# A two-layer perceiver on one core: layer 1 with x held by batch, pairs made by transposes, statistics counted where x is written

**Profiler page.** The page is one execution under the profiler, slowest core; times in us unless marked ns, Lnnn a source line. Parts: engine busy times, 40 slices in busy tenths (PEclk is TensorE's granted clock), DMA queues, the critical chain, the costliest instruction groups (busy, mean ns, idle before and its releaser), DMA issues. The chain is left out here.

```text
span 1955.5 us, 57759 instructions
## 1 busy us (share of the span) xinstructions
PE 1397.7 (71%) x21186; PEld 1052.1 (54%) x21186; DVE 1248.4 (64%) x3896; ACT 988.8 (51%) x2628; POOL 608.5 (31%) x622
## 2 busy tenths in 40 slices
PE   3888888888677368986599986886318843079890
PEld 2666666666555343443379954554116632079890
DVE  5899898998577955665535546445118967456562
ACT  3888888887364245662235414665115642045450
POOL 2455454543111033321330060110015510560606
PEclk7999999999688678996799997998759975589995
DMA  6233232320101200002211115341470223132323
GB/s 145 56 79 82 73 86 70 85 71 13 20 2 68 94 1 1 1 1 76 74 42 47 43 44 115 109 150 48 87 171 2 43 44 89 38 91 63 95 58 87
DMA packets 155516, 125.47 MB, mean 64 GB/s; under 512 B 18568, under 2 KB 145360, under 8 KB 155344
## 3 DMA queue, kind: packets, MB, share of 16 engines
q1 hardware_dynamic: 149200, 110.43, 21.6%
q0 software_dynamic: 6144, 12.60, 2.2%
HBM read 90.46 MB, written 32.54 MB: 63 GB/s over the span
## 5 line engine op out<-in xcount | busy, mean ns | idle before, releaser
L469 ACT ACTIVATE a_prob<-a_prob,a_bias 128x256 f32<-128x256 f32 x512 | 252.8, 496 | 16.0 <-DVE a_score_l L552 15.9
L532 DVE CUSTOM_DVE_ANT_0 a_prob<-a_pS,a_mask_f 128x256 f32<-128x256 f32 x512 | 186.2, 420 | 32.0 <-PE a_pS L658 21.3
L433 POOL TENSOR_TENSOR a_spreader<-a_share,a_qmask 128x512 f32<-128x512 f32 x64 | 65.8, 1048 | 195.2 <-DVE a_share L569 195.2
L426 POOL TENSOR_SCALAR a_mask_f<-a_mask_i 128x1028 f32<-128x1028 int32 x32 | 118.9, 3716 | 5.1 <-issue 2.5
L658 PE MATMUL a_pS<-a_ctxT,a_q_heads 32*32 32x256 f32 x4096 | 99.1, 396 | 26.0 <-ACT a_ctxT L456 13.3
L2065 POOL DMA_INDIRECT f_rows<-f_slots_out,f_slot x64 | 62.5, 976 | 126.1 <-issue 72.0
L669 PE MATMUL a_pA<-ident,a_prob 128*128 128x128 f32 x512 | 95.8, 310 | 4.8 <-ACT a_probT L478 4.1
L469 ACT ACTIVATION_READ_ACCUMULATOR a_prob<-a_prob,a_bias 128x1 f32 x512 | 96.5, 188 | 0.0
L669 PEld LDWEIGHTS a_pA<-ident,a_prob 128*128 128x128 f32 x512 | 71.6, 208 | 44.9 <-issue 43.9
L559 DVE COPY a_probT<-a_pB 128x512 f32<-128x512 f32 x128 | 88.0, 688 | 5.9 <-PE a_pB L673 5.9
L2863 PE MATMUL d_pS<-d_kx,d_qx 128*32 128x128 f32 x1024 | 36.8, 285 | 72.6 <-POOL d_kx L2730 70.4
(11 more groups left out here) (533 smaller groups left out, 4138.3 us busy)
## 6 DMA issues: line engine op xcount, KB each, us to landing
a_mask_i<-in_mask_Bx1xSxS_ik SPq DMA_DIRECT2D x128, 128.5 KB, 4.0
a_ctx_n<-in_ctx SPq DMA_DIRECT2D x32, 512.0 KB, 4.0
c_ctx_n<-in_ctx SPq DMA_DIRECT2D x32, 512.0 KB, 3.5
f_slots_in<-zero SPq DMA_DIRECT2D x20, 256.0 KB, 3.2
f_rows<-f_slots_in SPq DMA_DIRECT2D x80, 64.0 KB
f_slots_out<-f_res SPq DMA_DIRECT2D x80, 64.0 KB, 1.6
e_slots_in<-zero SPq DMA_DIRECT2D x10, 256.0 KB, 3.0
e_rows<-e_slots_in SPq DMA_DIRECT2D x40, 64.0 KB, 1.8
```

What stands on the lines that cost most here:

```text
L426: nc.gpsimd.tensor_scalar(mask_f[:, s, :, :], mask_i[:, o, :, :], 0.0, MASKED, ALU.is_equal, ALU.mult).then_inc(maskf_ready, 1)
L433: last = nc.gpsimd.tensor_tensor(spreader[:, w, :, :], bcast(share[:, s, w, :], 2, S), bcast(qmask[:, :], 1, BG), ALU.mult)
L469: last = nc.scalar.activation(prob[:, s, b, g, :], prob[:, s, b, g, :], ACT.Exp, bias=bias[:, s, m:m + 1], scale=SCALE, accum_out=total[:, ...
L532: last = nc.vector.tensor_tensor_reduce(prob[:, s, b, g, :], pS[:, g, e, :], mask_f[:, s, b, 0:KC * P], 1.0, LOWEST, ALU.add, ALU.max, top ...
```

**Old kernel.**

| what | us |
|---|---|
| median of three runs | 1956.23 (1956.03 to 1959.64) |
| the profiled execution's own time | 1957.28 |
| its span in the profile | 1955.5 |
| PE, DVE, ACT, POOL busy in the span | 1397.7, 1248.4, 988.8, 608.5 |

**Task.**

```python
q, k, v = query @ Wq.T + bq, key @ Wk.T + bk, value @ Wv.T + bv      # cross-attention, 257 context rows
scores = where(mask, -1e9, (q @ k.T) / sqrt(128))
out = softmax(scores) @ v
...
Q = (x @ Wq.T).reshape(16, b, s, 8)      # self-attention; a plain reshape of (b, s, 128),
K = (x @ Wk.T).reshape(16, b, s, 8)      # so a "head" takes 8 batches, and a "batch" of a head
V = (x @ Wv.T).reshape(16, b, s, 8)      # two rows of x, as 32 positions of 8 features
out = (softmax(Q @ K.T) @ V).reshape(b, s, 128)
y = out + x
return (y - mean(y, (1, 2))) / sqrt(var(y, (1, 2)) + eps)            # over a whole batch
...
scores = softmax(x @ gate_w.T)           # feed-forward: 8 experts, the best 2 of each row
sel = top_k(scores + expert_bias, 2)
out += w2[e].T @ (silu(w1[e] @ row) * (w3[e] @ row)),  row = x * its score
```

**Change tried.** Statistics of x are counted by `count_rows` at the place where each part writes its last values of x, and `layernorm` no longer does so except at the start; it now works in one part instead of two. In layer 1, x goes to DRAM once and comes back with the batch on partitions and the row on tiles. Cross-attention's product with Wv is made after the loop, for all tiles, and half of each tile's context transposes stand later in PE's order. Self-attention's q, k and v are one product of 384 columns for each row, and their pairs are made by 96 transposes on PE with copies by ACT and DVE; its output returns by 32 transposes. Copies that staged q and k on ACT are gone, and the copy `d_shares` is ACT's instead of DVE's. The norm over a batch needs only one partition's values. Cross-attention's weights are loaded at the kernel's start, and the experts' weights in the block of `route`.

```diff
+def load_early(sp, env):
+
+    i = env.i
+    sp.dma_start(env.router[:, 0:8], i["L0_ffn_router_w"]).then_inc(env.router_here, 16)
+    sp.dma_start(env.wq[:, :], i["L1_xattn_Wq"]).then_inc(env.xattn_here, 16)
+    sp.dma_start(env.wk[:, :], i["L1_xattn_Wk"]).then_inc(env.xattn_here, 16)
+    sp.dma_start(env.wv[:, :], i["L1_xattn_Wv"]).then_inc(env.xattn_here, 16)
+    sp.dma_start(env.bq[:, :], i["L1_xattn_bq"].unsqueeze(1)).then_inc(env.xattn_here, 16)
+    sp.dma_start(env.bk[:, :], i["L1_xattn_bk"].unsqueeze(1)).then_inc(env.xattn_here, 16)
+    sp.dma_start(env.bv[:, :], i["L1_xattn_bv"].partition_broadcast(P)).then_inc(env.xattn_here, 16)
+    sp.dma_start(env.left[:, :], i["ctx_1024"][:, 2 * P, :]).then_inc(env.xattn_here, 16)
+
+
+def count_rows(nc, env, tiles):
+
+    for t in tiles:
+        nc.vector.bn_stats(env.stats[:, bass.ds(t, 1), :, :].rearrange("p t a b -> p (t a b)"),
+                           env.x[:, bass.ds(t, 1), :].rearrange("p t d -> p (t d)")).then_inc(env.counted, 1)
...
+            if arrivals is not None:
+                for h in range(PARTS):
                     dve.wait_ge(arrivals[h], 16)
-                for t in range(h * PT, (h + 1) * PT):
-                    st.then(nc.vector.bn_stats(stats[:, t, :, :].rearrange("p a b -> p (a b)"), x[:, t, :]))
-
...
-            statistics(0)
-            moments(0)
-            statistics(1)
...
+                    count_rows(nc, env, range(h * PT, (h + 1) * PT))
+            dve.wait_ge(env.counted, env.counts)
+            even, odd = stats[:, :, 0, :], stats[:, :, 1, :]
+            st.then(nc.vector.tensor_tensor(apart[:, :], even[:, :, 1], odd[:, :, 1], ALU.subtract))
+            st.then(nc.vector.tensor_tensor(square[:, :], even[:, :, 2], odd[:, :, 2], ALU.add)).wait()
+            st.then(nc.vector.scalar_tensor_tensor(apart[:, :], apart[:, :], D / 4.0, apart[:, :], ALU.mult, ALU.mult))
+            st.then(nc.vector.tensor_tensor(mean[:, :], even[:, :, 1], odd[:, :, 1], ALU.add)).wait()
+            nc.vector.tensor_tensor(square[:, :], square[:, :], apart[:, :], ALU.add).then_inc(square_ready, 1)
+            st.then(nc.vector.tensor_scalar(mean[:, :], mean[:, :], 0.5, None, ALU.mult))
+            dve.wait_ge(std_ready, 1)
+            st.then(nc.vector.reciprocal(rstd[:, :], std[:, :])).wait()
+            nc.vector.scalar_tensor_tensor(shift[:, :], mean[:, :], -1.0, rstd[:, :], ALU.mult, ALU.mult).then_inc(rstd_ready, 1)
+            for n in range(NB):
+                for t in range(n * GRP, n * GRP + (LAST if by_act(n) else GRP)):
+                    last = nc.vector.tensor_scalar(xln[:, t, :], x[:, t, :], mean[:, t:t + 1], rstd[:, t:t + 1], ALU.subtract, ALU.mult)
+                last.then_inc(normal_v, 1)
...
                 if is_tile(n):
                     dve.wait_ge(projected, n + 1)
                     nc.vector.tensor_tensor(env.x[:, n, :], pX_out, env.x[:, n, :], ALU.add).then_inc(added, 1)
+                if is_tile(n - 1):
+                    dve.wait_ge(added, n)
+                    count_rows(nc, env, [n - 1])
...
 
+        @block.sync
+        def _(sp):
+            r.load_experts(sp, *experts)
...
             def prefetch(sp):
+                sp.dma_start(x_there.rearrange("(t a) s d -> (a s) t d", a=TB), env.x[:, :, :]).then_inc(x_written, 16)
                 sp.dma_start(mask_u[:, :, :], mask_in.rearrange("(t b) q k -> (b q) t k", b=TB)).then_inc(mask_here, 16)
-                sp.dma_start(wq[:, :], i["L1_xattn_Wq"]).then_inc(const_in, 16)
-                sp.dma_start(wk[:, :], i["L1_xattn_Wk"]).then_inc(const_in, 16)
-                sp.dma_start(wv[:, :], i["L1_xattn_Wv"]).then_inc(const_in, 16)
-                sp.dma_start(bq[:, :], i["L1_xattn_bq"].unsqueeze(1)).then_inc(const_in, 16)
-                sp.dma_start(bk[:, :], i["L1_xattn_bk"].unsqueeze(1)).then_inc(const_in, 16)
-                sp.dma_start(bv[:, :], i["L1_xattn_bv"].partition_broadcast(P)).then_inc(const_in, 16)
-                sp.dma_start(left[:, :], ctx_in[:, LEFT, :]).then_inc(const_in, 16)
-                for j in range(QUAD):
-                    load(sp, j, j)
-                for b in range(TB):
...
+            @block.sync
+            def _(sp):
+                for j in range(QUAD):
+                    load(sp, j, j)
+                for b in range(TB):
+                    sp.dma_start(left_b[b * S:(b + 1) * S, :, :], ctx_in[b::TB, LEFT, :].partition_broadcast(S)).then_inc(left_here, 16)
+                sp.wait_ge(x_written, 16)
+                sp.dma_start(env.x[:, :, :], x_there).then_inc(x_back, 16)
...
+                dve.wait_ge(x_back, 16)
+                nc.vector.tensor_tensor(env.x[:, :, :], env.x[:, :, :], bcast(bv[:, :], 1, NT), ALU.add)
...
-                if is_tile(i - 1):
-                    t, o = bass.ds(i - 1, 1), (j - 1) % QUAD
-                    dve.wait_ge(projected, i)
-                    dve.wait_ge(share_ready, i)
-                    nc.vector.scalar_tensor_tensor(env.x[:, t, :], bcast(pY[:, 0:D], 1, 1), share[:, o:o + 1], env.x[:, t, :], ALU.mult, ALU.add).then_inc(added, 1)
                 if is_tile(i):
                     dve.wait_ge(attended, i + 1)
                     need(dve, attn_turned, i - 1)
 
                     nc.vector.scalar_tensor_tensor(bcast(attn[:, j % 2, :], 1, 1), left_b[:, bass.ds(i, 1), :], prob[:, j, LEFT:SK], bcast(pO[:, 0:D], 1, 1),
-                                                   ALU.mult, ALU.add).then_inc(attn_ready, 1)
+                                                   ALU.mult, ALU.add).then_inc(attn_sum, 1)
+                    dve.wait_ge(attn_sum, i + 1)
+                    dve.wait_ge(share_ready, i + 1)
+                    nc.vector.tensor_scalar(attn[:, j % 2, :], attn[:, j % 2, :], share[:, j:j + 1], None, ALU.mult).then_inc(attn_ready, 1)
...
+            for n in range(NB):
+                g = slice(n * TILES_BLK, (n + 1) * TILES_BLK)
+                dve.wait_ge(projected, n + 1)
+                nc.vector.tensor_tensor(env.x[:, g, :], env.x[:, g, :], pY[:, n % 2, :].rearrange("p (t d) -> p t d", d=D), ALU.add).then_inc(added, 1)
+                if n >= 1:
+                    dve.wait_ge(added, n)
+                    count_rows(nc, env, range((n - 1) * TILES_BLK, n * TILES_BLK))
+            dve.wait_ge(added, NB)
+            count_rows(nc, env, range(NT - TILES_BLK, NT))
...
+                if is_tile(i + 2):
+                    turn_context(1, (j + 2) % QUAD)
...
-                if is_tile(i - 1):
-                    pe.wait_ge(attnT_ready, i)
-                    need(pe, added, i - 1)
-                    nc.tensor.matmul(pY[:, 0:D], lhsT=attnT[:, :], rhs=wvT[:, :], start=True, stop=True).then_inc(projected, 1)
...
+            pe.wait_ge(attnT_ready, NT)
+            for n in range(NB):
+                if n >= 2:
+                    pe.wait_ge(added, n - 1)
+                for q in range(n * TILES_BLK, (n + 1) * TILES_BLK):
+                    last = nc.tensor.matmul(pY[:, n % 2, q % TILES_BLK * D:(q % TILES_BLK + 1) * D], lhsT=g_all[:, q::S], rhs=wvT[:, :],
+                                            start=True, stop=True)
+                last.then_inc(projected, 1)
...
+            def rows_of(m):
+
+                return rows[:, m % 2, :, m // 2, :]
+
+            def product(m):
+                return pQ[:, m % FRONT_BANKS, 0:W].rearrange("p (x c) -> p x c", c=CG)
+
+            MOVES = 3 * POS // PER
+
+            def bank_of(m):
+
+                return pQ[:, (S + m) % FRONT_BANKS, :]
+
+            def moved(m):
+
+                c, o = ORDER[m // (POS // PER)], m % (POS // PER) * PER
+                return pairs[c][:, :, o:o + PER].rearrange("p b o -> p o b"), bank_of(m).rearrange("p (o b) -> p o b", o=PER)
...
-                write("k")
-                write("q")
...
-                sp.wait_ge(out_ready, HT)
-                leave(sp, 0)
-                sp.wait_ge(out_written, 16)
-                come_back(sp, 0)
-                sp.wait_ge(out_ready, NT)
-                leave(sp, 1)
...
-                        pool.wait_ge(q_staged, i + 3)
-                        flat_q = qs[:, s, :, :].rearrange("p a s -> p (a s)")
-                        nc.gpsimd.tensor_tensor(qx[:, s, :, :, :].rearrange("p j a s -> p j (a s)"), bcast(flat_q, 1, PJ), bcast(jmask[:, :], 2, P),
+                        q = columns(i + 2, "q").rearrange("p a o -> p (a o)")
+                        nc.gpsimd.tensor_tensor(qx[:, s, :, :, :].rearrange("p j a o -> p j (a o)"), bcast(q, 1, PJ), bcast(jmask[:, :], 2, P),
                                                 ALU.mult).then_inc(queries_ready, 1)
-                        pool.wait_ge(k_staged, i + 3)
-                        nc.gpsimd.tensor_tensor(kx[:, s, :, :, :], bcast(ks[:, s, :, :], 2, PR), bcast(bcast(rmask[:, :], 1, TB), 3, POS),
...
+                for m in range(0, S, 2):
                     act.wait_ge(projected, m + 1)
```

(151 more changed lines are left out.)

303 lines of the change are left out of this document (102 added, 201 removed).

**After the run.** Change in run time: -5.0%.

The kernel after takes 1856.14 us (median, 1852.0 to 1859.84) against 1956.13 us before (1951.96 to 1959.64), a ratio of 0.9501 with a 95% interval from 0.948 to 0.9522. The span of the profiled execution fell from 1955.5 to 1853.3 us, 102.2 us.

The account below looks back on a forecast made before the run. DMA trips and DVE were taken to set layer 1's pace, DVE the layernorms'. Terms 50 + 19 + 9 + 29 + 14 - 12 - 8 = 101 us less gave about 1856 us, range 1830 to 1888.

Parts of the forecast that it names:

- The way into self-attention: Layer 1, before self-attention's tiles: 96 transposes with 24 copies, put at 16 us, replace ACT's 67.97 us wait; about 50 us less.
- Self-attention's tiles: Layer 1: the shares' copy moves from DVE to ACT, the tile falls from 3.9 us to about 3.3; 19 us less.
- From the last tile to the next layernorm: After self-attention's tiles: output's trip and two halves, 39 us, become a new norm with statistics at 30; 9 us less.
- The layernorms: Five lose 6.4 us of statistics and a little more; half of one returns after layer 0's cross-attention; 29 us less together.
- Cross-attention's loop: Layer 1: each tile loses 0.49 us of PE and fills a wait for probT; 14 us less.
- Behind that loop: Layer 1, after cross-attention's loop: the products and adds there give back 12 us.
- x's trip: Layer 1: adds 4 MB to a stretch with DMA share 0.94, and left_b's issues take 10.15 us; 8 us more.
- The side on which the kernel would have been slower: About 1965 us if strided copies and transposes run several times longer, PE's clock stays lower and x's trip delays cross-attention; slower 0.02.

**Why the time came out where it was forecast, and which terms did not.**

The measured 1856.14 us are those forecast. The two largest terms held in mechanism and size. That the sum fits to the us is luck: the smaller terms missed by 2 to 6 us each, on both sides, and cancel.

- **The way into self-attention** (50 us less forecast, 51.5 measured) is the main cause. Before, q, k and v went out to DRAM and came back, with ACT idle for 67.97 us and nothing to run meanwhile. With these trips alone left out of the kernel before, the same way took 68.1 us less. The 96 transposes that stand in their place end 15.4 us after the last product copy, where 16 were forecast. That agreement is partly luck: their copies were put at 0.61 us and take 1.05 on ACT and 1.04 on DVE, and ACT and DVE share them, twelve each. Ahead of them, the products were forecast to take what they took before, and did within 0.1 us in this trace; in three kernels with the same code there they took 1.7 us more.
- **Self-attention's tiles** (19 less forecast, 19.8 measured). DVE set the tile, through a copy of the softmax shares that took 0.95 us because it waited for POOL's product. With this copy alone put back on DVE in the kernel after, the kernel took 1869.7 us in place of 1856.1, and the tile 3.55 us in place of 3.17. PE now sets the tile, busy 29.59 of 30 us, as forecast; the tile was forecast to go from 3.9 to 3.3 us, and in the mean over the 31, the shorter last ones included, it went from 3.80 to 3.17. The first tile also came 2.8 us sooner, which was not forecast: the clock granted while it ran was 0.86 in the mean, against 0.71 behind the long idle wait of before (1396 to 1408 and 1453 to 1468). With the trips alone left out it came 1.7 us sooner, at a clock of 1.00; what made the rest was not tried.
- **From the last tile to the next layernorm** (9 less forecast, 12.7 measured). Eight transpose groups, one pass of statistics and one mean for each partition took 27.0 us, estimated at 30. No run takes these parts apart.
- **The layernorms** (29 less forecast for the five, 26.0 measured). Each fell by 7.5 us, 37.7 in all, where 6.4 and a little more were forecast. The step that failed is where the counts of the statistics come back: half of one layernorm's count, in layer 0's cross-attention alone. That part, named for its busy DVE, took nothing that can be seen: 472.0 us against 473.5, where the kernel before without its trips, with the same code there, had 469.4. Delta attention took 3.8 us more and the feed-forward 9.4. In the feed-forward a count stands in DVE's order ahead of what a product of PE waits for, and behind one of these waits PE's granted clock fell to 0.86 in 12 us where it had been 1.00. With the counts of these two parts put back into the layernorms the feed-forward took 247.0 us in place of 256.5 and delta attention 399.5 in place of 402.5. The kernel took 1859.7 us, not to be told from after: with the layernorm behind each, the feed-forward gained 3.2 us and delta attention lost 3.3.
- **Cross-attention's loop** (14 less forecast, 8.4 measured). PE was relieved, and the loop ran into the time a context load takes to land, 3.6 us for a tile of 3.27: PE waited 13.9 us for it in 85. With half of each load left out the kernel took 1842.6 us, and the tile 2.86 us in place of 3.27. The forecast reckoned with PE's work and with a wait for a copy of ACT, and put the loads at nothing.
- **Behind that loop** (12 more forecast, 16.2 measured). The products with Wv, now made for all tiles behind the loop, were put too low. Their weights are read with a stride of 32 elements, and a weight load takes 312 ns where it took 188 in the loop; 64 of them take 14.1 us, and DVE waits 5.7 us for PE. PE sets this stretch, not DVE. That the stride makes the load longer is read from these rows; no run changes it alone.
- **x's trip** (8 more forecast, 5.5 measured, from the layernorm to the first tile of cross-attention). The forecast charged it to the busy DMA, and the DMA share was indeed 1.05 at 267 GB/s in the first 25 us. But DVE waited only 1.71 us for x's return. The cost is in what stands behind it: the add of a bias to x, 4.42 us, had been done while PE worked and now came last, and PE stood idle for 6.67 us, where it was 0.53. Behind that the clock was at its lower level, and the first tile needed 11.3 us in place of 8.0. The block of products ahead of it began 2.2 us sooner behind the layernorm and was 1.8 us shorter. All this is read from the rows; no run leaves x's trip out.

The side on which the kernel would have been slower did not appear: the strided copies take 1.7 times the plain ones on ACT and 1.5 times on DVE, not several times, and the clock was 1.00 in the transposes and in the tiles.

The Trainium skill, page SBUF — State Buffer, section Who interferes with whom, says that a DVE copy in a two-port mode and a GpSimd instruction exclude each other for a whole instruction, and that whichever issues first decides who blocks. The traces agree on the copy's side: the shares' copy takes 0.23 us when it starts ahead of POOL's product of 1.04 us, and when it starts behind, it ends 0.08 us after that product's end. In which mode the copy ran, no row shows.

**What to carry to other kernels.**

A reordering through DRAM costs its whole wait where the next stage needs all of it before it can start; transposes with strided copies did the same here in a quarter of the time. Work taken from a place where it ran alone and put between an engine's other work must stand behind what another engine waits for. Placed ahead of it, the counts of one layernorm, 6.4 us, cost 9.4 us in the feed-forward, part of them through PE's clock. The same holds for work that must wait for a transfer: the bias add that went behind x's return kept PE idle for 6.67 us, though the transfer itself was late by only 1.71. And when a loop gets shorter, hold its new length against the time to landing of its loads, not against their bandwidth: the DMA share in the loop was only 0.48 here (1240 to 1325).

**What the runs showed of the hardware that was not expected.**

- A copy of 128x512 from PSUM into SBUF with 128 bytes between neighbouring elements took 1.05 us on ACT and 1.04 on DVE; the copies of the same size before, whose targets are pairs of neighbouring elements, took 0.61 and 0.69. The Trainium skill, page SBUF — State Buffer, section Specifications (TRN2), says that SBUF has lines of 16 bytes and needs two accesses or more to a line for full bandwidth; the traces agree with it.
- A weight load of 128x128 with a stride of 32 elements took 312 ns, at either level of the clock, against 188 ns for one without at a clock of 1.00.
- One and the same DVE copy of 128x128 took 0.23 us or 0.56 to 1.07 us, by whether POOL was already at work when it started, and then ended 0.08 us behind POOL's product.
- PE's clock fell to its lower level behind an idle wait of 2.23 us in the shared expert and not behind one of 3.00 us 15 us later.
